# A perceiver layer on one core: first context rows issued ahead of the second tile of x, and the second tile's norm moved behind their copies

**Profile.** One profiled execution on the slowest core, in us unless ns is written; L12 is line 12 of the kernel. 1 busy time (PEld: TensorE's weight loads), 2 busy tenths in 40 slices (PEclk: granted clock), 3 DMA queues, 4 the chain that ended last, 5 costly groups with the idle time before them and its releaser, 6 DMA issues.

```text
span 1338.8 us, 21058 instructions
## 1 busy us (share of the span) xinstructions
PE 1314.4 (98%) x7315; PEld 823.8 (62%) x7316; DVE 735.8 (55%) x1373; ACT 349.6 (26%) x614; POOL 178.7 (13%) x189
## 2 busy tenths in 40 slices
PE   6999999999999999999999999999999999999999
PEld 3444444444444444456888888899897677777743
DVE  4345455544444444467877778757444454454446
ACT  2311111111111111133444443442122332232300
POOL 1000000000000000003000005502332300000055
PEclk9999999999999999999999999999999999999999
DMA  9999999999999999831466753141759999999897
GB/s 342 411 396 394 394 395 398 396 387 381 374 367 384 362 365 350 305 138 72 149 253 250 270 200 126 64 135 74 264 200 340 283 303 292 293 304 293 288 329 253
DMA packets 122194, 387.28 MB, mean 289 GB/s; under 512 B 12160, under 2 KB 34688, under 8 KB 122016
## 3 DMA queue, kind: packets, MB, share of 16 engines
q1 hardware_dynamic: 117024, 369.87, 75.8%
q0 software_dynamic: 5120, 16.78, 3.5%
HBM read 328.41 MB, written 58.20 MB: 289 GB/s over the span
## 4 chain that ended last, share of the span: by engine, by line
PE 95%; DMA 2%; DVE 1%; SPq 1%; issue 0%; ACT 0%; ACTq 0%; DVEq 0%
PE ps L1969 14%; PE ps L1871 12%; PE ps L2042 12%; PE ps L2032 11%; PE ps L2321 5%; PE ps L1919 4%; PE ps L1930 4%; PE ps L1922 4%; PE ps L1825 4%; PE ps L2419 2%; PE ps L2411 2%; PE ps L2078 2%; PE ps L2337 2%; PE ps L2343 2%; PE ps L2340 2%; PE ps L1947 2%
## 5 line engine op out<-in xcount | busy, mean ns | idle before, releaser
L787 ACT ACTIVATE arena<-ps 128x512 f32<-128x512 f32 (+2 forms) x148 | 76.8, 531 | 569.1 <-PE ps L1825 248.7
L1969 PE MATMUL ps<-arena 128*64 128x512 f32 (+1 forms) x832 | 192.3, 594 | 0.0
L1871 PE MATMUL ps<-arena 128*64 128x512 f32 (+1 forms) x1024 | 178.1, 504 | 1.7 <-DMA arena<-ctx_t 1.0
L2042 PE MATMUL ps<-split 128*128 128x256 f32 x1344 | 170.6, 285 | 1.1 <-DVE split L1336 1.1
L2042 PEld LDWEIGHTS ps<-split 128*128 128x128 f32 x1344 | 163.6, 191 | 7.1 <-issue 6.3
L2032 PE MATMUL ps<-split 128*128 128x512 f32 x648 | 157.5, 396 | 0.3 <-DVE arena L1403 0.3
L1238 DVE SCALAR_TENSOR_TENSOR arena<-arena,hbar 128x512 f32<-128x512 f32 x128 | 90.5, 749 | 91.5 <-PE ps L1930 89.9
L1871 PEld LDWEIGHTS ps<-arena 128*64 128x64 f32 x1024 | 65.5, 137 | 121.8 <-issue 119.4
L2032 PEld LDWEIGHTS ps<-split 128*128 128x128 f32 x648 | 118.9, 188 | 28.4 <-issue 3.5
L1969 PEld LDWEIGHTS ps<-arena 128*64 128x64 f32 (+1 forms) x832 | 58.4, 137 | 112.3 <-issue 112.3
L1171 DVE TENSOR_REDUCE small<-ps 128x1 f32<-128x1601 f32 x15 | 27.4, 1825 | 126.3 <-PE ps L1871 126.3
(11 more groups left out here) (226 smaller groups left out, 1841.1 us busy)
## 6 DMA issues: line engine op xcount, KB each, us to landing
arena<-ctx_n SPq DMA_DIRECT2D x128, 768.0 KB, 11.7
arena<-ctx_t SPq DMA_DIRECT2D x122, 800.5 KB, 16.2
split<-parts_low SPq DMA_DIRECT2D x39, 768.0 KB, 7.1
split<-parts_low SPq DMA_DIRECT2D x39, 512.0 KB, 4.9
moe_in<-zero SPq DMA_DIRECT2D x3, 3328.0 KB, 13.6
moe_out<-arena SPq DMA_DIRECT2D x39, 256.0 KB, 4.7
stage_raw<-w1t SPq DMA_DIRECT2D x8, 768.0 KB, 5.6
parts_high<-split SPq DMA_DIRECT2D x8, 768.0 KB, 7.2
```

The lines of the kernel that those rows point to most:

```text
L787: return nc.scalar.activation(o, i, ACT.Copy)
L1871: last = mm(bank(n)[S * h:S * (h + 1), 0:w], qT[:, k, S * h:S * (h + 1)], ctxT[h][:, k, at_j:at_j + w], start=(k == 0), stop=(k == KD - 1))
L1969: last = mm(bank(7)[S * h:S * (h + 1), :], ET[0:w, c, S * h:S * (h + 1)], ctxN[h][0:w, c, :], start=(c == 0), stop=(c == JC - 1))
L2042: last = mm(dst[:, 2 * P * m:2 * P * (m + 1)], w[a][:, k, c], tokens[b][:, k, :], start=(k + i == 0), stop=(k == KD - 1 and i == 2))
```

**Old kernel.**

| what | us |
|---|---|
| time, median of 3 runs (1341.83 to 1343.41) | 1343.4 |
| the profiled execution, its own time | 1340.48 |
| its span in the profile | 1338.8 |
| PE busy | 1314.4 (98%) |
| DVE busy | 735.8 (55%) |
| ACT busy | 349.6 (26%) |
| PE waits for ctx_n before its first transposes (L1887), 3 times, to 37 us | 3.7 |
| transfer of bsim: issued at 3.15, from issue to landing | 7.4 |
| transfer of row_a: issued at 3.93, from issue to landing | 7.9 |
| transfer of bqkc: issued at 15.00, from issue to landing | 15.3 |

**Task.**

```python
x: (32, 64, 512)   ctx: (32, 1601, 512)
hc = layernorm(x)
Sim = (hc @ w1)[:, :, None] + (ctx @ w2)[:, None, :] + einsum('bid,bjd->bij', hc * w3, ctx) + b_sim[0]
A = softmax(Sim, axis=2)
hq_hat = einsum('bij,bjd->bid', A, ctx)
Batt = softmax(max(Sim, axis=2), axis=1)
hc_bar = einsum('bi,bid->bd', Batt, hc)
x = x + concatenate([hc, hq_hat, hc * hq_hat, hc * hc_bar]) @ W_qv + b_qv
...
```

**Patch.** SP issues the first two parts of the first tile's ctx_n ahead of the second tile of x and row_a, then the other three parts, then bsim. The second tile of x now raises x_in[1]. On DVE the dot product with row_a and the norm of the second tile move from ahead of the copies (`first_copies`) to a place between the copies of part 1 and of part 2. On ACT the square root of that norm moves to behind the copies of part 1.

```diff
-            def load_ctx_N(t, first):
-                for q in range(NP):
+            def load_ctx_N(t, first, lo=0, hi=NP):
+                for q in range(lo, hi):
...
             load_ctx_T(0, True, 0, 1)
-            sp.dma_start(X[:, 1:2, :], x_v[:, 1:2, :]).then_inc(x_early, 16)
+            load_ctx_N(0, True, 0, 2)
+            sp.dma_start(X[:, 1:2, :], x_v[:, 1:2, :]).then_inc(x_in[1], 16)
+            sp.dma_start(row_a[:, :], w1.partition_broadcast(P)).then_inc(const_in, 16)
+            load_ctx_N(0, True, 2, NP)
             sp.dma_start(bsim[:, :], b_sim.partition_broadcast(P)).then_inc(const_in, 16)
-            sp.dma_start(row_a[:, :], w1.partition_broadcast(P)).then_inc(const_in, 16)
-            load_ctx_N(0, True)
...
             normed_copy(0, 0, True)
-            sqrt_of_var(1, 1, 2)
             for q in range(NP):
                 for g in range(6 * q, 6 * min(q + 1, NP - 1) + (2 if q == NP - 1 else 0), 2):
                     act.wait_ge(first_done, g + 1)
                     copy(*first_piece(q, 0, g)).then_inc(first_act, 1)
+                if q == 1:
+                    sqrt_of_var(1, 1, 2)
...
             norm_a(0, True)
             queries(0, True)
-            dve.wait_ge(const_in, 32)
-            row_dot(0)
-            dve.wait_ge(x_early, 16)
-            row_stats(1).then_inc(stats_ready, 1)
-            finish_norm(1, 2, 1, 2)
-            dve.wait_ge(hcT_done, 1)
-            dve.wait_ge(hc2_ready, 1)
-            normed(hc, 1).then_inc(hc_ready, 1)
+
+            def second_row():
+                dve.wait_ge(const_in, 32)
+                row_dot(0)
+                dve.wait_ge(x_in[1], 16)
+                row_stats(1).then_inc(stats_ready, 1)
+                finish_norm(1, 2, 1, 2)
+                dve.wait_ge(hcT_done, 1)
+                dve.wait_ge(hc2_ready, 1)
+                normed(hc, 1).then_inc(hc_ready, 1)
...
             first_copies(0)
             first_copies(1)
+            second_row()
             first_copies(2)
             block_maxima(0)
```

More of the change, by code:

```diff
@@ L1302, in _ @@
             batch_weights(0, True)
-            dve.wait_ge(x_early, 32)
+            dve.wait_ge(x_early, 16)
             for t in range(2, TW):
@@ L1309, in _ @@
             stage_a(2, 0)
-            dve.wait_ge(x_early, 48)
+            dve.wait_ge(x_early, 32)
             for t in range(TW, TX):
@@ L1319, in _ @@
             stage_a(TX - 2, (TX - 2) % 2)
-            dve.wait_ge(x_in[1], 16)
+            dve.wait_ge(x_in[1], 32)
             with dve.Fori(TY, T) as t:
```

**After the run.** The edit cost 0.77% of the run time.

| | before | after |
|---|---|---|
| median, us | 1342.87 (6 runs, 1339.01 to 1358.59) | 1351.21 (6 runs, 1347.36 to 1358.97) |
| ratio of after to before | | 1.0077, 95% interval 1.0044 to 1.0110 |
| the profiled execution, us | 1340.48 | 1358.97 |
| end of the first scores, us from the start | 36.16 | 44.09 |
| last scores of the first stage begin | 556.10 | 565.69 |

The change makes the kernel slower. The ratio is worth 10.3 us, with an interval of 5.9 to 14.8 us (0.0077, 0.0044 and 0.0110 times 1342.87); the medians lie 8.3 us apart. The run of 1358.59 us before counts as slow, and the ratio, which compares means, leaves it out.

The account below looks back on a forecast made before the run. Context rows bound the first 37 us. First scores end at 28.3 + 13.4 = 41.7 us, 5.5 later than 36.16, a shift kept to the end: 1348.9 us, 8 times in 10 between 1346.6 and 1351.0.

Parts of the forecast that it names:

- this step: DVE's second norm, now between copies of parts 1 and 2, waits for row_a and bsim both; DVE and ACT stand still.
- bsim's landing: On the transfer queue: bsim, issued behind all context rows, does not overtake them and lands near 28.3 us.
- dot product to normed tile: On DVE, from bsim's landing: the second tile's norm takes 3.5 us.
- from there to the products behind the transposes of part 3: DVE's copies of part 2 1.8 us, first maximum 0.7, one copy of part 3 0.6; TensorE's last transposes 0.4.
- from there to the end of the first scores: On TensorE: the same products as before, 6.3 us, plus about 0.1 of handovers.
- The step that failed: Between norm and products: DVE's copies and maximum set the pace, with only 0.4 us for TensorE's last transposes.
- the shift would reach the end whole: From the next tile on TensorE hardly waits, so the first scores' 5.5 us delay carries to the kernel's end.
- The gain: On the queue: without bsim's tiny packets ahead of the rows, about 1.4 us is saved; part 3 lands near 26.2.
- The strongest way to the other side: bsim lands by 20 us, the norm fits DVE's idle time, only the 1.4 us gain counts: 1342.0 us; no separate chance.

**Why the prediction was right in its cause and too low in its size.**

**Main cause: a wait that counts too much.** The change puts the norm of the second tile between the copies of parts 1 and 2, and its first wait asks for both small rows, row_a and bsim, while bsim is now issued behind all context rows. DVE stood still until 28.43 us (8.30 us), ACT with it, and TensorE waited 6.85 us with its four banks full. With the wait split, so that only row_a and the second tile of x hold the norm and all else is as changed, the kernel took 1342.87 us, a ratio of 0.9989 to before; with bsim alone moved late in the kernel before it took 1358.76 us. The forecast had this step right, from the count of 32 in the diff and from one row: a small transfer issued behind bulk landed behind it. It put bsim's landing at 28.3 us; DVE went on at 28.43. The Trainium skill, in DMA: Bandwidth & Descriptors, section "Queues, rings and completion order", says that each DMA engine takes a queue's descriptors in ring order, though a later one may finish its write before an earlier one; in both profiles of the changed kernel bsim came behind the bulk (28.43 and 28.67 us).

**The size was too low.** Forecast: 5.5 us more, 1348.9 us, at most 1351.0. Measured: 1351.21 us, ratio 1.0077. By the trace the last scores of the first stage begin 9.59 us later (8.91 in a second profile of the same kernel). The forecast gave 13.4 us from bsim's landing to the end of the first scores, in three pieces. The last two columns are the changed kernel and the one whose 28 extra products kept TensorE busy in the stall, where the clock was 1.00 up to the end of the first scores.

| us | forecast | changed | TensorE kept busy |
|---|---|---|---|
| dot product to normed tile | 3.5 | 3.96 | 4.33 |
| from there to the products behind the transposes of part 3 | 3.5 | 5.19 | 3.39 |
| from there to the end of the first scores | 6.4 | 6.51 | 6.40 |

- *The step that failed: the transposes between the norm and the products, priced at the undisturbed clock.* The forecast let DVE's copies and maximum set the pace there (3.1 us) and gave TensorE 0.4 us for the last transposes. But the wait that the forecast itself had found let the clock fall to 0.50; the transposes took 226 ns instead of 122, and 21 of them alone 4.74 us. That piece took 5.19 us and not 3.5. With TensorE kept busy, and nothing else changed, it took 3.39. Behind the norm the low clock cost 1.91 us in all (5.19 + 6.51 = 11.70 against 9.79 us; 1.03 us in the second profile of the changed kernel, where the stall was shorter), each figure from one trace.
- *A second fall of the clock*, near 46 to 52 us, cost 1.66 us. The forecast held that the shift would reach the end whole and had no term for more. The stall doesn't explain it: it came with the wait split, where no long stall is, and stayed away with bsim alone late in the kernel before, behind a wait of 14.88 us. Five of the six traces with the new order of issue have it and neither of the two with the old; whether the change brings it, or chance, stays open.
- *The norm* took 3.96 us instead of 3.5. DVE's small product of mean and rstd took 0.63 us instead of 0.16 and ended at 31.80 us, just when POOL's addition did (30.53 + 1.26 = 31.79).

The sum: 28.43 + 13.4 - 36.16 = 5.67 us by the forecast's path; 0.46 for the norm, 1.69 and 0.11 for the two pieces behind it and 1.66 for the second fall make 9.59 us.

**The gain was put too high, and the landing was in part luck.** Moving bsim was to free 1.4 us of the queue ahead of part 3, the size of a dip of the transfer rate at 8 to 10 us. No run shows that this was bsim's: with bsim alone moved behind the rows the dip stayed, and part 0 came at 15.58 us against 15.60. With the whole new order and the wait split, part 3 was there at 26.93 us, 0.7 earlier than before and not 1.4; landings differ by more than that between two profiles of one kernel. In the kernel with the wait split bsim landed at 27.9 us (issued at 11.98, 15.9 us to landing), 1.0 us behind part 3, where the forecast had 2.1, without a row for it. The two errors run against each other, so that the forecast of bsim's landing came within 0.13 us partly by luck.

**The strongest way to the other side**, bsim landing early and out of order by 20 us, did not happen in any trace where it was issued late (27.9 us, and DVE going on at 28.43, 28.67, 28.69, 28.55 and 29.05 us).

What stays open: the timed ratio is worth 10.3 us (5.9 to 14.8), the trace's 9.59 us lie inside, and the scatter of 10 us and more between runs of one kernel, in both kernels, hides anything finer. In the first profile of the changed kernel the part of the span behind the first stage was 8.8 us longer than before; 6.8 us of that is idle time of TensorE near the end that had no releaser and was absent in the second profile, and its cause wasn't found.

**What to carry to other kernels.**

When an issue moves back in a queue, look up every wait that counts its semaphore, not the place where its data is read: a joint count makes the earliest reader wait for the latest arrival. Give data needed at different times different counts, here at no cost. When a forecast contains a stall of TensorE of several microseconds, price the work behind it at the lower clock, not at the durations of the undisturbed trace.

**What the runs showed of the hardware that was not expected.**

- A wait of 2.40 us was followed by transposes at half clock (3.85 us for 18, with bsim put back ahead of row_a in the changed kernel), a wait of 1.69 us was not (2.18 us for 18, with the wait split). One trace each.
- The clock can fall behind short waits alone. Right behind the first scores, where TensorE has two waits of 0.9 and 0.8 us (44.7 to 46.9 us in the changed kernel), five of eight traces show a fall and three do not, with waits of the same length within 0.03 us. Each time it cost about 1.66 us (521.6 against 519.9 us from the first to the last scores of the stage).
- A DVE instruction with two inputs in SBUF was held by a POOL addition. For the product of mean and rstd (128x1), 0.16 us when alone, the timeline of the changed kernel with 54 extra products in the stall has

```profile
31.24 1.27 POOL L691 TENSOR_TENSOR arena<-arena,row_b 128x512 f32<-128x512 f32 x1 [23.66 <-DMA bqkc<-b_qk]
...
31.44 1.09 DVE L1114 SCALAR_TENSOR_TENSOR nmr<-mean,rstd 128x1 f32<-128x1 f32 x1
```

It ends at 32.53 us, as the addition does at 32.51. The Trainium skill, in SBUF — State Buffer, section "Who interferes with whom", says that a DVE instruction with two SBUF inputs contends with a GpSimd instruction that reads SBUF, and that the order of issue decides which of them is held; here the addition had begun first, and in the five traces where the two met the ends lie 0.01 to 0.02 us apart.
